# Attention: key projections of the next group beside steps 0 and 2 of the second head, the output projection's second part beside step 4

## The diff under test

Three entries of the table move to earlier steps of the second head. The key projection of the first half, `("S", 1, 0)`, goes from step 3 to step 0; that of the second half, `("S", 1, 1)`, from step 4 to step 2; the second part of an output projection, `("W", 1, 1)`, from step 5 to step 4. Nothing is added to or taken from the work. The turns of the two PSUM banks follow the table: in the second head the order was PV 1, W (1,0), S (1,0), S (1,1), W (1,1), PV 2 and becomes S (1,0), PV 1, S (1,1), W (1,0), W (1,1), PV 2, behind S (0,1) in both.

```diff
@@ -870,12 +870,12 @@
     (0, 7): ([("X", 1, 1), ("W", 0, 0)], [("W", 0, 1), ("S", 0, 1)]),
-    (1, 0): ([], []),
+    (1, 0): ([("S", 1, 0)], []),
     (1, 1): ([("PV", 1)], []),
-    (1, 2): ([], [("W", 1, 0)]),
-    (1, 3): ([("S", 1, 0)], []),
-    (1, 4): ([("S", 1, 1)], [("G", 1)]),
-    (1, 5): ([("W", 1, 1)], [("PV", 2)]),
+    (1, 2): ([("S", 1, 1)], [("W", 1, 0)]),
+    (1, 3): ([], []),
+    (1, 4): ([("W", 1, 1)], [("G", 1)]),
+    (1, 5): ([], [("PV", 2)]),
     (1, 6): ([], []),
     (1, 7): ([("W", 2, 0)], [("W", 2, 1)]),
 }
```

## What the kernel has to compute

```python
def attn(x, wq_sem, wk_sem, wq_geo, wk_geo, wv, wo, gate_logit):   # x: 1 x 1024 x 256
    # H, DS, DG, DV = 16, 64, 64, 128
    qs   = (x @ wq_sem).reshape(b, sl, H, DS)
    ksem = (x @ wk_sem).reshape(b, sl, H, DS)
    qg, kg = _rope((x @ wq_geo)...), _rope((x @ wk_geo)...)
    v = (x @ wv).reshape(b, sl, H, DV)
    scores = g * qs.ksem / 8 + (1 - g) * qg.kg / 8          # g = sigmoid(gate_logit), per head
    attn = softmax(where(causal, scores, -1e9))
    return einsum('bhqk,bkhd->bqhd', attn, v).reshape(b, sl, H * DV) @ wo
x = x + attn(layernorm(x), ...)
```

## The kernel as it stood

| | |
|---|---|
| time, median of three runs | 761.42 us |
| profiled execution, its own time | 762.47 us |
| its span in the profile | 760.7 us |
| TensorE busy | 658.0 us (86%) |
| VectorE busy | 486.1 us (64%) |
| ScalarE busy | 395.0 us (52%) |
| granted TensorE clock, 352 us to 455 us | 1.00 |
| TensorE busy in one group's second head, 428.6 us to 455.0 us | 24.34 us of 26.40 |
| VectorE busy there | 20.33 us |
| ScalarE busy there | 17.84 us |
| TensorE transposes waiting for VectorE's low parts (L1366), 200 us to 640 us | 11.2 us in 14 waits |
| TensorE waiting for the low part of a value product (L1409), same stretch | 2.8 us in 8 waits |

### Its profile

The page is one execution under the profiler, slowest core; times in us unless marked ns, Lnnn a source line. Parts: engine busy times, 40 slices in busy tenths (PEclk is TensorE's granted clock), DMA queues, the critical chain, the costliest instruction groups (busy, mean ns, idle before and its releaser), DMA issues. The chain is left out here.

```text
span 760.7 us, 12911 instructions
## 1 busy us (share of the span) xinstructions
PE 658.0 (86%) x3792; PEld 570.4 (75%) x3792; DVE 486.1 (64%) x1285; ACT 395.0 (52%) x880; POOL 289.8 (38%) x257
## 2 busy tenths in 40 slices
PE   4799936599899899979989988998998995979990
PEld 4688824498798798869879867887987984868870
DVE  6744385667857857737686782776768776664434
ACT  4354422575756746736575672665656652334530
POOL 1277171654363344306436431433643000057325
PEclk9799966699999999999999998999999999579995
DMA  8856331510302303122030230203202001926724
GB/s 299 311 149 165 97 105 49 138 45 26 98 11 60 97 2 71 43 58 51 20 97 19 52 99 3 70 1 97 58 13 70 1 1 45 374 69 172 139 89 141
DMA packets 37270, 66.64 MB, mean 88 GB/s; under 512 B 5904, under 2 KB 18064, under 8 KB 37072
## 3 DMA queue, kind: packets, MB, share of 16 engines
q1 hardware_dynamic: 32688, 53.42, 23.5%
q0 software_dynamic: 4512, 12.33, 7.2%
HBM read 37.68 MB, written 11.27 MB: 64 GB/s over the span
## 5 line engine op out<-in xcount | busy, mean ns | idle before, releaser
L1227 ACT ACTIVATE at_probs<-at_S,at_low 128x128 f32<-128x128 f32 (+7 forms) x128 | 95.4, 745 | 40.2 <-DVE at_low L1355 39.9
L1366 DVE TENSOR_TENSOR at_pt<-at_TR,at_pt 128x512 fp32r<-128x512 f32 (+1 forms) x192 | 100.6, 552 | 20.5 <-ACT at_pt L1236 18.7
L1355 DVE CUSTOM_DVE_ANT_0 at_S<-at_S,st_mask 128x128 f32<-128x128 f32 (+7 forms) x128 | 97.0, 758 | 16.1 <-PE at_S L1469 13.8
L1236 ACT ACTIVATE at_pt<-at_TR 128x512 fp32r<-128x512 f32 (+1 forms) x192 | 87.1, 490 | 31.9 <-PE at_TR L1500 31.2
L1500 PE MATMUL at_TR<-all_consts,at_probs 128*128 128x128 f32 x576 | 86.3, 277 | 15.2 <-DVE at_pt L1366 11.9
L447 POOL DMA_INDIRECT f_rows<-xn_dram,f_sources x62 | 59.5, 960 | 81.2 <-DVE f_sources L630 56.6
L1500 PEld LDWEIGHTS at_TR<-all_consts,at_probs 128*128 128x128 f32 x576 | 66.6, 141 | 26.1 <-DVE at_pt L1366 14.8
L1096 POOL TENSOR_TENSOR at_rot<-at_rot,st_cs 128x512 f32<-128x512 f32 x14 | 18.0, 1287 | 169.2 <-ACT at_x L1251 169.2
L1467 PE MATMUL at_S<-at_qk 128*128 128x512 f32 (+1 forms) x192 | 73.3, 382 | 9.1 <-issue 8.9
L1467 PE MATMUL at_M<-at_pt,at_v 128*128 128x512 f32 x192 | 67.8, 353 | 0.9 <-DVE at_pt L1366 0.9
L1469 PE MATMUL at_S<-at_qk 128*128 128x512 f32 (+1 forms) x192 | 67.4, 351 | 0.0
(11 more groups left out here) (190 smaller groups left out, 1686.9 us busy)
## 6 DMA issues: line engine op xcount, KB each, us to landing
at_qk<-at_rot SPq DMA_DIRECT2D x120, 128.0 KB, 2.4
f_w_routed<-in_w_ffn SPq DMA_DIRECT2D x16, 768.0 KB, 11.0
y_dram<-f_rows SPq DMA_DIRECT2D x30, 256.0 KB, 2.9
st_raw_qk<-in_w_qk SPq DMA_DIRECT2D x9, 512.0 KB, 3.4
xn_dram<-f_rows SPq DMA_DIRECT2D x4, 512.0 KB, 8.8
st_raw_vo<-in_w_v SPq DMA_DIRECT2D x8, 256.0 KB, 2.7
st_raw_vo<-in_w_o SPq DMA_DIRECT2D x8, 256.0 KB, 2.8
f_w_raw<-in_w_ffn SPq DMA_DIRECT2D x4, 384.0 KB, 4.8
```

The costliest lines, as they stand in the source:

```text
L1227: act.activation(probs_of(i, n), scores_of(i, n), ACT.Exp, bias=low[:, i % 4:i % 4 + 1], scale=-1.0, accum_out=total[:, i % 4:i % 4 + 1]). ...
L1236: act.activation(pt_cells(HI, i // QT, kt0, n, i % QT), TR[:, (BATCH[i] + c) % 2, 0:n, :], ACT.Copy)\
L1355: dve.tensor_tensor_reduce(scores_of(i, n), scores_of(i, n), mask[:, N - n:N], 1.0, 3.0e38, ALU.add, ALU.min, low[:, i % 4:i % 4 + 1]).the ...
L1366: dve.tensor_tensor(pt_cells(LO, i // QT, kt0, n, i % QT), TR[:, (BATCH[i] + c) % 2, 0:n, :], pt_cells(HI, i // QT, kt0, n, i % QT).bitcas ...
```

## Forecast, written ahead of the run

The prediction took TensorE and VectorE in turn to bound the second head's end. Step 5's transposes starting 2.0 us later in seven groups made 14 us, 13 of them taken: 774 us, 763 to 780 in 8 of 10 cases.

## On the chip

The edit cost 2.0% of the run time.

The changed kernel takes 779.76 us, the median of four runs (776.57 to 782.07), against 762.53 (760.64 to 767.52) of the kernel before. The ratio is 1.0199, 95% interval 1.0158 to 1.024: it is slower, by about 15 us by the ratio.

What follows compares the result with a forecast made beforehand.

Steps and rivals of the forecast that it cites:

- The mask of step 2 comes 3.3 us later: Second head: two key projections of 1.40 us plus 0.5 us bank wait move this mask from 436.74 to about 440.0.
- From the mask to the transposes of step 5 8.35 us, instead of 9.66: Second head, from step 2's mask: 9.66 - 2.68 (low part, wait) + 0.87 (addition) + 0.5 (exponential) = 8.35 us.
- The mask stands in VectorE's order ahead of the second key's low part: Step 2's mask on VectorE: standing first, it keeps that low part from filling the wait for scores; no separate size.
- TensorE and VectorE set the end of the head in turn: Second head's end: these two engines set it; nothing behind step 5's transposes has slack to return their 2.0 us delay.
- the 2.0 forecast: Step 5's transposes in the second head: claimed to start at about 448.4, 2.0 us later than before.
- The other side, 757 us: Steps 3 to 5: VectorE keeps up, the 0.64 us wait goes, 4.5 us over seven groups; over 0.5% faster had 0.13.

## Review

### Why the prediction came true, and which of its reasons did not

The main cause: the change puts TensorE's work into a stretch of each group where TensorE was already busy without a gap, and takes it out of one where VectorE and ScalarE then set the pace. From the mask (VectorE) of the second head's first tile to the mask that step 2 of that head makes, TensorE was busy for 14.22 of 14.22 us before; with both key projections in it this stretch takes 17.60. From there to the next group's first mask, 14.23 us became 12.65. So 3.38 us are paid and 1.58 come back: 1.80 us per group, 12.7 us over seven groups. With the first key projection alone moved the kernel took 768.31 us, and 0.36 us more per group; with the second one and the output projection's part moved, 781.26 us, and 1.57 us more per group. With both keys moved and the output projection's part put back (776.44 us) the loss per group stayed within 0.02 us of the whole change's, so that part costs nothing, and the second key projection is the one that costs; it was not moved entirely alone.

Why so little comes back can be read step by step in the traces. The second key's low part (the rest that VectorE computes once ScalarE has rounded the high part) now stands on VectorE between the masks of steps 2 and 3, which are 3.49 us apart instead of 2.09. From the mask of step 3 to its exponential on ScalarE it is 1.04 us instead of 2.80, since the first key's high part no longer stands between them; from that exponential to the next group's first mask 8.12 instead of 9.34, since the second key's high part (1.19 us) is gone. Together that is 1.58.

The forecast was 774 us (763 to 780), and slower; measured were 779.76, close to the upper end, a ratio of 1.0199 (1.0158 to 1.024).

- *The mask of step 2 comes 3.3 us later, for two projections of 1.40 us and 0.5 us of waiting for a PSUM bank.* This step was right: the stretch up to it grew by 3.38 us. The value product, behind the first projection, began 9.45 us after the head's first mask instead of 7.47, so 1.98 later; the second projection makes up the other 1.40. The idle time shown at the bank is 0.35 us, but the wait costs 0.5: in the changed kernel's trace the product started 0.74 us after the matmul ahead of it (516.05 and 515.31), where two such matmuls otherwise start 0.24 us apart, before the first has ended.
- *From the mask to the transposes of step 5 8.35 us, instead of 9.66, since VectorE has one key's low part and its wait less (2.68 us), one residual addition more (0.87), and an exponential uncovered (0.5).* It was 8.34 us, and that it fits so well is luck: the terms were off and their errors cancel. With the first key projection alone moved the interval was 8.08 us, so moving it gave back 1.58 and not 2.68. The output projection's part cost 0.56 and not 0.87 (7.78 us with that part put back), and moving the second key took off another 0.30 (8.08 to 7.78), where 0.5 had been added.
- *The mask stands in VectorE's order ahead of the second key's low part, so this can't fill VectorE's gap.* The order is as said, but it is not the reason. With the two exchanged only 0.11 us per group came back: VectorE then waited 1.12 us for ScalarE's high part of that key. The gap is there (1.33 us), but in it neither the scores nor the key are ready.
- *TensorE and VectorE set the end of the head in turn, and nothing behind the transposes of step 5 has slack to give time back.* This step failed: it left out ScalarE. In the kernel before, ScalarE worked without a wait through the last 9.34 us up to the next group's first mask, and in the changed kernel through the last 8.12, but for the low part that VectorE computes at the very end. With the output projection's part back in its old step the transposes of step 5 started 0.56 us sooner relative to the mask, and the next group's first mask came no sooner. In the changed kernel these transposes came 2.06 us later than before, as the 2.0 forecast, but the next group's first mask only 1.80 later: 0.26 us were given back behind them.
- *The other side, 757 us, if VectorE keeps up and the wait of 0.64 us ahead of those transposes goes away.* The wait grew to 1.11 us instead. What it was worth in the kernel before no run shows: with one of two residual additions left out in each of the two output projections (0.8 us of VectorE per group) the wait was still 0.65 us, and the sum per group 28.44 us instead of 28.45. In the changed kernel with the same additions left out these transposes came 0.77 us sooner relative to the mask of step 2, and the next group's first mask 0.39.

Of the 14.3 us by which the attention grew in the trace, the groups' second heads account for 12.7. Another 1.3 us lie in one group's first head, the first behind a turn of the loop (39.75 us instead of 38.46); it scatters with the old table too, as the kernel before with those additions left out took 39.34 there. The profiled executions differ by 5.4 us more ahead of the attention, in code that is the same, and that start scattered between 143.0 and 149.0 us over all kernels of this study. What sets these scatters, and whether the change has a part in them, stays open. By the times alone the loss is 12 to 18 us, so they do not tell the 12.7 us from a few more.

The page "Perfetto Trace Analysis" of the Trainium skill, section "Optimization Strategy" under "Identifying Performance Opportunities", says that a kernel can have several regimes in which the most contended engine changes, and that interleaving them may then pay. The trace of the changed kernel agrees as far as the regimes go: within 30 us of one group TensorE (17.25 of 17.60 us), then VectorE (3.49 us without a wait from the mask of step 2 to that of step 3), then ScalarE (8.12 us) sets the pace. The change moved matmuls from the second and third into the first, for 1.80 us per group; that interleaving pays no run here shows.

The same page of the Trainium skill, under "Identifying the Most-Contended Engine", says that the busy share of the matmuls is not a good measure of how close TensorE is to its roofline, and names MFU (the matmul work done as a share of the peak) and the weight loads' share instead. Between the head's first mask and that of step 2, before the change, the matmuls were busy for all of the 14.22 us and the weight loads for 12.62, or 89%; a projection of 1.40 us added there made this stretch 1.31 us longer when it was the second, 2.09 when it was the first, with its wait for a bank. Here the stretch was as full as its matmul share said.

### What to carry to other kernels

Before work is moved along a table that all engines share, cut the loop at events that every variant has (here three masks) and read each engine's busy time in each stretch: an operation moved into a stretch costs what the full engine there pays for it, and gives back only as far as the next engine lets the old stretch shrink. So ask of every engine, also of one that is busy for only half of the span, where it works without a wait. A wait that ends at one engine is worth its length only if nothing behind it is set by a third engine; here 0.56 us won at one wait were gone 5 us later. And where the runs scatter by 1%, the repeats of a stretch within one trace, equal to a few hundredths of a microsecond, tell apart what the times can't.

### What the runs showed that had not been expected

The start of the attention, behind a first stage that no kernel here changed, moved by up to 6.0 us between profiled executions (143.0 to 149.0; even the kernels with the changed table cover that range), while the 30 us of one group repeated to within some 0.06 us in most groups. In the changed kernel's trace one group of the seven was longer, 30.89 instead of 30.24 us, and in that of the kernel before another one, 28.92 instead of 28.45; what caused it was not followed up.
